# A quarter of each squaring turned instead of multiplied, and softmax reciprocals spread by VectorE, in a graph network on eight cores

## The chip, the cores and the metric

The kernel runs on all eight cores of one Trainium2 chip. Each core holds its own copy of the weights and works on the batch in an order rolled by four, so that its own four graphs come first; there is no exchange between cores. The metric is the device time of the slowest core in microseconds. Before the change the median of three runs is 614.77 us (614.67 to 614.94). All tensors are fp32 but for a mask and a bias row in bf16.

## The reference, cut to what matters

Four blocks of a graph network, each with a residual and a layer norm behind it, on x of 32 graphs x 256 nodes x 128 features and one adjacency matrix of 256 x 256 for all. Two places of it are touched.

The first block begins with the largest eigenvalue of the symmetric matrix `L` (`jnp.linalg.eigvalsh(L)[-1]`), by which the matrix is scaled before it multiplies every graph's features. Then comes attention with four heads of 32 features:

```python
scores = jnp.einsum('bhnd,bhmd->bhnm', q, k) / np.sqrt(hd)
scores = jnp.where(adjacency[None, None] > 0, scores, -1e9)
attn = jax.nn.softmax(scores, axis=-1)
o = jnp.einsum('bhnm,bhmd->bhnd', attn, v)
x2 = _layernorm(x1 + (o.reshape(B, N, D) @ Wo + bo), g2, be2)
```

It goes on with a gelu layer (W1, W2) and a layer norm. The second block has batch norms over all 32 graphs, so every core computes the first block for all 32 graphs; the second block's last part, the third (attention) and the fourth (short LSTMs) are done for the core's own four graphs alone.

## The kernel before, in words

The kernel is written for each engine by hand: `build` (L185 on) holds one body for each of SyncE, GpSimd (POOL), ScalarE (ACT), TensorE (PE) and VectorE (DVE), and semaphores tie them together. Each engine takes its instructions strictly in the order in which its body gives them.

Squarings. The symmetric matrix, scaled, lies in `Pw[0]` as two tiles of 128 rows (`J` = 2) by 256 columns. Fifteen times (`SQUARINGS`) TensorE multiplies the matrix by itself: for each half `m` of the rows it sums two products over `c` in one bank of PSUM (L859), and ScalarE copies both halves to the other of `Pw` (L635). The banks alternate between `Sb` and `Pb`. TensorE begins the next squaring once both halves are copied (`s_sqe`). In squarings 5, 8 and 11 (`NORMALISED`) ScalarE's copy scales by a number which VectorE computes from the diagonal (L1178, L1246, L1247), with a column sum by TensorE between (`total`, L841). Behind each squaring TensorE does one piece of other work (`pre_turn`): the product of two graphs' features with Wc (`times_wc`, L815, four products) or of two graphs with the adjacency matrix (`times_adj`, L828, eight products); ScalarE copies what comes out (`evacuate_pre`, L621 and L625), and GpSimd subtracts (L505). Twice two 256 x 256 matrices are turned ahead of a squaring (`turn_matrix`, L793). After the last one come folded weights (L798 to L804) and the quotient of two sums, the eigenvalue.

Loop over 32 graphs. Below it every engine follows a list (`ORDER_A`) of steps with an offset each; the list is run through once for each two graphs, so that one repeat of it treats two graphs and steps of up to ten neighbouring graphs stand side by side. Names used later: TensorE `S` scores (L924), `P0` to `P3` turn the exponentials of a head (L933), `PV` (L948 and L953), `wo` (L963 to L965), `x2t` (L880), `w1` (L983), `w2` (L992, L994), `agg` (L888), `l1` (L1007). VectorE `S0` to `S3` mask the scores and take the row maximum (L1333), `rec` the reciprocal (L1325), `oT` multiplies (L1342), `st2` and `n2` the second layer norm (L1275, L1278, L1284), `t4` and `u4` later ones (L1373, L1384). ScalarE: exponentials with row sums (L664), copies of the turned ones (L677), `R` (L685), gelu (L695). GpSimd computes the reciprocal roots of the layer norms (`rs2`, L517 and L518).

The division of the softmax is made after the product with V, which stands turned: features on the partitions, nodes on the columns. So `rec` takes the reciprocal of the row sums, 128 nodes x 4 heads x 2 halves in one instruction. TensorE then multiplies, for each head and half, those reciprocals (one column broadcast to 32 columns of weights) by the identity; this gives a bank half whose 32 rows of a head hold the reciprocals along the columns. ScalarE copies that to `Rs`, and VectorE multiplies it with the product.

```python
pt.matmul(Ob[h * HD:(h + 1) * HD, N + j * P:N + (j + 1) * P],
          rinv[par][:, h, j:j + 1].broadcast_to([P, HD]), ident[:], ...)
```

`PV` waits for `dve["rinv"]`; `rec` waits for the exponentials of its graph and for the `PV` of the graph before (the buffers of `rinv` and `rsum` alternate).

Of the kernel before, what the change touches and what calls it, by code (L numbers as in the profile page):

```python
# [16 lines left out]
P = 128  # L17
# [3 lines left out]
N = 256  # L21
J = N // P
D = 128
HEADS = 4
HD = D // HEADS
# [6 lines left out]
NORMALISED = [5, 8, 11]  # L32
# [14 lines left out]
ACT = mybir.ActivationFunctionType  # L47
# [63 lines left out]
def wait(eng, s, v):  # L111

    if v > 0:
        eng.wait_ge(s, v)
# [70 lines left out]
def build(nc, t, out):  # L185

    with ExitStack() as ctx:
        def sb(name, shape, dt=F32, scope=ctx):
            return scope.enter_context(nc.sbuf_tensor(name, shape, dt))

        def sem(name):
            return ctx.enter_context(nc.semaphore(name))

        def sems(prefix, names):
            return {k: sem(f"{prefix}_{k}") for k in names}
# [9 lines left out]
        ident = sb("ident", [P, P])  # L205
        ones = sb("ones", [P, P])

        rows = sb("rows", [P, len(ROWS) * D + 2])
# [59 lines left out]
        inv = sb("inv", [P, REDUCTIONS, 2])  # L268
        deg = sb("deg", [P, 6 * J])

        sa = ExitStack()
        with ExitStack() as sp_:
            eye2 = sb("eye2", [P, J, N], scope=sp_)
            Sym = sb("Sym", [P, J, N], scope=sp_)
            Pw = [sb(f"Pw{i}", [P, J, N], scope=sp_) for i in range(2)]
# [8 lines left out]
        def tiles(name, dt=F32):  # L284
# [6 lines left out]
        V = [tiles(f"V{i}") for i in range(2)]  # L291
        nmax = sb("nmax", [P, HEADS, J], scope=sa)
        rsum = [sb(f"rsum{i}", [P, HEADS, J], scope=sa) for i in range(2)]
        rinv = [sb(f"rinv{i}", [P, HEADS, J], scope=sa) for i in range(2)]
        Ex = [sb(f"Ex{i}", [P, J, N], scope=sa) for i in range(HEADS)]
        Rs = sb("Rs", [P, N], scope=sa)
        oT = sb("oT", [P, N], scope=sa)
# [14 lines left out]
                             for b in range(OWN)] for k in range(4))  # L312
        u5, u6, zT, yT, x6aT, h0T, h1T = ([Hall[:, 0, OWN + 7 * b + k, :] for b in range(OWN)] for k in range(7))
        u5, u6 = ([m.rearrange("p (j d) -> p j d", j=J) for m in k] for k in (u5, u6))
        R2, x6, y, yb, U1, V2t = ([sb(f"{k}_{i}", [P, J, D]) for i in range(OWN)]
                                  for k in ["R2", "x6", "y", "yb", "U1", "V2t"])
# [14 lines left out]
        Hd, Sb, Pb, Wb = bank[0:4], bank[0:2], bank[2:4], bank[4:6]  # L331
        Ob, Hb = bank[6], bank[7]
# [5 lines left out]

        s_adj, s_const, s_eye = sem("s_adj"), sem("s_const"), sem("s_eye")  # L340
        s_sq, s_sqe, s_part, s_tot = sem("s_sq"), sem("s_sqe"), sem("s_part"), sem("s_tot")
        s_deg, s_turned, s_read = sem("s_deg"), sem("s_turned"), sem("s_read")

# [7 lines left out]
        SQUARED = [[J * k + m + 1 + (k >= TURN_AH) + (k >= TURN_G) for m in range(J)] for k in range(SQUARINGS)]  # L351
# [8 lines left out]
        dve = sems("dve", ["e2", "st1", "z1", "e1", "rinv", "oT", "st2", "n2", "st3", "t4", "u4", "st4", "bnH"])  # L360
# [62 lines left out]
        def pre_turn(k):  # L423
            if k == 0 or k % 2:
                return (k + 1) // 2, None
            return None, k // 2 - 1
# [4 lines left out]
        def y_bank(k):  # L431
            return Hb if k < EARLY else Wb[1]

        def u_bank(k):
            return Ob if k < EARLY else Wb[0]
# [178 lines left out]
        def _(a):  # L614
            def evacuate_pre(y=None, u=None):

                if y is not None:
                    a.wait_ge(pre["y"], y + 1)
                    wait(a, pre["wm"], y - 1)
                    wait(a, pre["u"], y - 1)  # L620
                    a.activation(Yt[y % 2][:], y_bank(y)[:].rearrange("p (b j d) -> p b j d", b=2, j=J), ACT.Copy)\  # L621
                     .then_inc(pre["yt"], 1)
                if u is not None:
                    a.wait_ge(pre["u"], u + 1)
                    a.activation(U[:, 2 * u:2 * u + 2], u_bank(u)[:].rearrange("p (b j d) -> p b j d", b=2, j=J),  # L625
                                 ACT.Copy)\
                     .then_inc(pre["U"], 1)

            for k in range(SQUARINGS):
                if k in NORMALISED:  # L630
                    a.wait_ge(s_mats, NORM[k])
                for m in range(J):
                    a.wait_ge(s_sq, SQUARED[k][m])
                    scale = inv[:, NORMALISED.index(k) + 1, 1:2] if k in NORMALISED else 1.0
                    e = a.activation(Pw[(k + 1) % 2][:, m, :], (Sb, Pb)[k % 2][m][:, 0:N], ACT.Copy, scale=scale)  # L635
                e.then_inc(s_sqe, 1)
                y, u = pre_turn(k)
                evacuate_pre(y, u)
            a.wait_ge(s_const, 16 * NLOADS)
# [147 lines left out]
        def _(pt):  # L787
# [16 lines left out]
                    mm = pt.matmul(Pb[0][:, 0:N], ones[:], A_T[:, c, :], start=(c == 0), stop=(c == J - 1))  # L804
                mm.then_inc(pre["fold"], 1)

            def times_wc(k):

                for i, a in enumerate(XT_GROUPS[:-1]):
                    if 2 * k == a:  # L810
                        pt.wait_ge(s_xt[i], 16)
                wait(pt, pre["yt"], k)
                for i in range(2):
                    for j in range(J):
                        mm = pt.matmul(y_bank(k)[:, i * N + j * P:i * N + (j + 1) * P], xT[:, 2 * k + i, j * P:(j + 1) * P],  # L815
                                       w["L0_gnn_Wc"][:], start=True, stop=True)
                mm.then_inc(pre["y"], 1)

            def times_adj(k):

                pt.wait_ge(pre["yt"], k + 1)
                wait(pt, pre["U"], k)
                if k == EARLY:
                    pt.wait_ge(s_read, 1)
                for i in range(2):
                    for j in range(J):
                        for c in range(J):
                            mm = pt.matmul(u_bank(k)[:, i * N + j * P:i * N + (j + 1) * P], A_T[:, c, j * P:(j + 1) * P],  # L828
                                           Yt[k % 2][:, i, c, :], start=(c == 0), stop=(c == J - 1))
                mm.then_inc(pre["u"], 1)  # L830

            def multiply(y, u):
                if y is not None:
                    times_wc(y)
                if u is not None:
                    times_adj(u)

            def total(r, out_, rhs):

# [5 lines left out]
            for k in range(SQUARINGS):  # L845
                src = Pw[k % 2]
                if k == TURN_AH:
                    pt.wait_ge(s_mats, AHAT)
                    turn_matrix(Turned, Ah)
                if k == TURN_G:  # L850
                    pt.wait_ge(s_mats, REFINE)
                    pt.wait_ge(s_turned, 1)
                    turn_matrix(Turned, G)
                if k:
                    pt.wait_ge(s_sqe, k)
                for m in range(J):
                    bk = (Sb, Pb)[k % 2][m]
                    for c in range(J):
                        mm = pt.matmul(bk[:, 0:N], src[:, c, m * P:(m + 1) * P], src[:, c, :],  # L859
                                       start=(c == 0), stop=(c == J - 1))  # L860
                    mm.then_inc(s_sq, 1)
                if k in NORMALISED:
                    r = NORMALISED.index(k) + 1
                    total(r, Tot[:, 0:1], part[:, r, 0:1])
                if k == 0:
                    pt.wait_ge(pre["wc"], 1)
                multiply(*pre_turn(k))

            pt.wait_ge(s_sqe, SQUARINGS)
            folded_weights()  # L870
# [67 lines left out]
            def PV(b, par):  # L938

                for h in range(HEADS):  # L940
                    pt.wait_ge(act_PT[h], b + 1)
                pt.wait_ge(act["v"], b + 1)
                pt.wait_ge(dve["rinv"], b + 1)

                wait(pt, dve["n2"], b)
                for j in range(J):
                    for h in range(HEADS):
                        pt.matmul(Ob[h * HD:(h + 1) * HD, N + j * P:N + (j + 1) * P],  # L948
                                  rinv[par][:, h, j:j + 1].broadcast_to([P, HD]), ident[:], start=True, stop=True,
                                  skip_group_check=True)  # L950
                for k in range(J):
                    for h in range(HEADS):
                        mm = pt.matmul(Ob[h * HD:(h + 1) * HD, 0:N], V[par][:, k, h * HD:(h + 1) * HD],  # L953
                                       PTs[par][:, k, h, :], start=(k == 0), stop=(k == J - 1),
                                       skip_group_check=True)
                mm.then_inc(pe["PV"], 1)
# [182 lines left out]
            for s in range(STREAMS):  # L1139
                pt.wait_ge(L_dve[s]["h"], NU)  # L1140
                pt.wait_ge(L_act[s]["f"], NF)
                for j in range(SB * J):
                    mm = pt.transpose(bank[4 * s + 1][:, j * P:(j + 1) * P],
                                      windows(s, 1, 0)[:, j * P:(j + 1) * P], ident[:])
# [3 lines left out]
        def _(d):  # L1148
# [171 lines left out]
            def rec(b, par):  # L1320

                for h in range(HEADS):
                    d.wait_ge(act_exp[h], b + 1)
                wait(d, pe["PV"], b - 1)
                d.reciprocal(rinv[par][:], rsum[par][:]).then_inc(dve["rinv"], 1)  # L1325

            def S(h):
                def step(b, par):
# [188 lines left out]
            for s in range(STREAMS):  # L1517
# [7 lines left out]
                for j in range(SB * J):  # L1525
                    e = d.bn_aggr(mvE[s][:, j, :], bnE[s][:, j, :])
                    chain(e) if j < SB * J - 1 else e.then_inc(e_["st"], 1)

            for s in range(STREAMS):
                d.wait_ge(e_["rs"], s + 1)  # L1530
                for j in range(SB * J):
                    e = d.tensor_scalar(u7[s][:, j, :], u7[s][:, j, :], mvE[s][:, j, 0:1],
                                        rsE[s][:, j:j + 1], ALU.subtract, ALU.mult)
# [33 lines left out]
```

## Time and profile before

| | |
|---|---|
| Median of three runs | 614.77 us |
| The profiled execution | 615.13 us, its span 613.3 us on the slowest core |
| Spans of the eight cores | 611.4 to 613.3 us, mean granted clock of TensorE 0.986 to 0.989 |
| Squarings with the work beside them | about 10 to 62 us |
| Loop over 32 graphs, attention | first `PV` at 94.7 us, last at 451.2 us |
| Reciprocals `rec` | 32, from 88.2 to 450.5 us |

The profile is of one execution on one core. A line names the engine, the line of the kernel, the operation, and what is written from what; `xN` merges N instructions that follow one another. Each fp32 product stands as two records (two passes), a turn as one. The start of a line is that of its first instruction; the duration of a merged line runs to the modelled end of its last, so that lines of TensorE overlap, and the distance between starts says how long the group held the engine. A bracket at the end of a line gives the idle time before it and the releaser that ended it.

### The profile page before, as it was taken

To read this page: it belongs to the slowest core of one execution; us is meant where nothing else is said; L and a number is where in the kernel's file an instruction comes from. 1 tells how busy PE (TensorE), PEld (TensorE's weight loads), DVE (VectorE), ACT (ScalarE), POOL (GpSimd) and SP (SyncE) were. 2 spreads that over 40 slices of the span, in tenths; PEclk is the share of its full clock that TensorE was granted. 3 is DMA by queue.
4 is the path that set the end of the run, shared out by engine and by line. 5 is a ranking of instruction groups with operands and counts; after the bars stand their busy time and mean duration, and the time that the engine had idled before them with its cause. 6 is when DMAs were issued, how large, how long until landed. Compare 5 with 4: busy or idle time off the path is not lost.

```text
span 613.3 us, 14419 instructions; the slowest of 8 cores (611.4 to 613.3 us)
## 1 busy us (share of the span) xinstructions
PE 565.3 (92%) x4610; PEld 460.2 (75%) x4610; DVE 433.2 (71%) x1758; ACT 425.5 (69%) x1163; POOL 234.4 (38%) x461
## 2 busy tenths in 40 slices
PE   4999799999999999999999999999989998999993
PEld 3989798767877777787787787787668645896882
DVE  5531744888888889989989989987766446473446
ACT  1444366878988988988888888888862772727662
POOL 1222343275365375374374374373254004030111
PEclk9999999999999999999999999999999999899987
DMA  8940000011011011011010010000000000000001
GB/s 250 323 124 0 2 2 2 3 35 35 3 36 35 2 37 34 3 37 27 11 36 23 16 36 16 21 3 1 3 1 2 0 0 1 1 2 1 1 0 35
DMA packets 14011, 18.38 MB, mean 30 GB/s; under 512 B 880, under 2 KB 10864, under 8 KB 13296
## 3 DMA queue, kind: packets, MB, share of 16 engines
q1 hardware_dynamic: 13936, 17.46, 9.9%
q8 instruction: 37, 0.61, 0.4%
q14 instruction: 38, 0.31, 0.2%
HBM read 16.94 MB, written 0.52 MB: 28 GB/s over the span
## 4 chain that ended last, share of the span: by engine, by line
PE 53%; DVE 13%; ACT 6%; issue 4%; POOL 2%; POOLq 0%; DVEq 0%; ACTq 0%
PE bank L933 8%; PE bank L924 5%; PE bank L1032 5%; PE bank L1007 4%; PE bank L994 4%; PE bank L1123 4%; PE bank L888 4%; DVE bnH L1399 2%; PE bank L953 2%; PE bank L875 2%; DVE bank L1333 2%; PE bank L965 2%; PE bank L910 2%; PE bank L911 2%; PE bank L880 2%
## 5 line engine op out<-in xcount | busy, mean ns | idle before, releaser
L664 ACT ACTIVATE Ex<-bank,nmax 128x256 f32<-128x256 f32 x256 | 119.4, 480 | 41.9 <-DVE nmax L1333 41.9
L1333 DVE CUSTOM_DVE_ANT_0 bank<-bank,MaskBias 128x256 f32<-128x256 f32 x256 | 101.4, 450 | 23.5 <-PE bank L924 22.6
L677 ACT ACTIVATE PTs<-bank 128x512 f32<-128x512 f32 x128 | 74.0, 625 | 3.0 <-PE bank L933 2.8
L517 POOL TENSOR_TENSOR ve<-mv,eps 128x2 f32<-128x2 f32 x104 | 21.8, 210 | 141.9 <-DVE mv L1278 141.0
L518 POOL TENSOR_TENSOR rs<-ve,nhalf 128x2 f32<-128x2 f32 x104 | 72.8, 700 | 8.1
L933 PE MATMUL bank<-ident,Ex 128*128 128x128 f32 x512 | 71.4, 275 | 1.5 <-ACT Ex L664 1.5
L933 PEld LDWEIGHTS bank<-ident,Ex 128*128 128x128 f32 x512 | 59.2, 140 | 9.2 <-ACT Ex L664 4.7
L664 ACT ACTIVATION_READ_ACCUMULATOR Ex<-bank,nmax 128x1 f32 x256 | 54.0, 211 | 0.0
L1275 DVE BATCH_NORM_STATS2 bn<-bank 128x6 f32<-128x128 f32 x128 | 31.6, 289 | 18.7 <-PE bank L994 13.7
L505 POOL TENSOR_TENSOR Hall<-rows,Yt 128x512 f32<-128x512 f32 x16 | 20.8, 1299 | 55.0 <-ACT Yt L621 55.0
L924 PE MATMUL bank<-QK 32*128 32x256 f32 x512 | 36.7, 399 | 3.3 <-issue 1.6
L888 PE MATMUL bank<-AhT,Xn 128*128 128x256 f32 x128 | 36.2, 405 | 1.7 <-POOL Xn L566 1.7
L994 PE MATMUL bank<-weights,hT 128*128 128x128 f32 x256 | 37.3, 275 | 0.0
L1333 DVE DVE_READ_ACCUMULATOR2_ANT nmax<- 128x1 f32 x256 | 36.0, 141 | 0.0
L1007 PE MATMUL bank<-aggT,weights 128*128 128x256 f32 x128 | 33.9, 388 | 1.5 <-DVE n L1373 0.4
L924 PEld LDWEIGHTS bank<-QK 32*128 32x128 f32 x512 | 23.9, 184 | 14.5 <-issue 14.0
L1284 DVE TENSOR_SCALAR n<-bank,mv,rs 128x128 f32<-128x128 f32 x64 | 23.2, 404 | 16.0 <-POOL rs L518 16.0
L888 PEld LDWEIGHTS bank<-AhT,Xn 128*128 128x128 f32 x128 | 21.7, 189 | 16.4 <-issue 11.5
L994 PEld LDWEIGHTS bank<-weights,hT 128*128 128x128 f32 x256 | 33.8, 192 | 0.1
L983 PE MATMUL bank<-x2T,weights 128*128 128x256 f32 x128 | 33.1, 381 | 0.8 <-DVE x2T L1359 0.8
L953 PE MATMUL bank<-PTs,V 128*32 128x256 f32 x512 | 33.6, 379 | 0.0
L528 POOL TENSOR_TENSOR rs<-ve,nhalf 128x2 f32<-128x2 f32 x32 | 22.2, 695 | 29.0 <-DVE ve L1300 29.0
(244 smaller groups left out, 1426.2 us busy)
## 6 DMA issues: line engine op xcount, KB each, us to landing
Tring<-in_xT SPq DMA_DIRECT2D x16, 256.0 KB, 3.3
Xring<-in_x SPq DMA_DIRECT2D x16, 256.0 KB, 4.3
Hall<-in_xT SPq DMA_DIRECT2D x1, 2048.0 KB, 18.9
weights<-in_weights SPq DMA_DIRECT2D x1, 1152.0 KB, 10.8
Hall<-in_xT SPq DMA_DIRECT2D x1, 1024.0 KB, 13.4
Wih<-in_L_gnn_WihT SPq DMA_DIRECT2D x1, 1024.0 KB, 21.2
Whh<-in_L_gnn_WhhT SPq DMA_DIRECT2D x1, 1024.0 KB, 23.9
Hall<-in_xT SPq DMA_DIRECT2D x1, 768.0 KB, 8.0
```

The lines of the kernel that those rows point to most:

```text
L518: return g.tensor_tensor(out_, tmp, nhalf[:, 0:n_], ALU.pow)
L664: e = a.activation(Ex[h][:, j, :], Hd[h][:, j * N:(j + 1) * N], ACT.Exp, scale=-1.0, bias=nmax[:, h, j:j + 1], accum_out=rsum[par][:, h, j ...
L677: a.activation(PTs[par][:, :, h, :], Hd[h][:].rearrange("p (k n) -> p k n", k=J), ACT.Copy)\
L888: mm = pt.matmul(bk[:, 0:N], lhs[:, c, :], rhs[:, c, :], start=(c == 0), stop=(c == J - 1))
L924: mm = pt.matmul(Hd[h][:, j * N:(j + 1) * N], heads[:, 0, j * P:(j + 1) * P], heads[:, 1, :], start=True, stop=True)
L933: mm = pt.transpose(Hd[h][:, k * N + j * P:k * N + (j + 1) * P], Ex[h][:, j, k * P:(k + 1) * P], ident[:])
L953: mm = pt.matmul(Ob[h * HD:(h + 1) * HD, 0:N], V[par][:, k, h * HD:(h + 1) * HD], PTs[par][:, k, h, :], start=(k == 0), stop=(k == J - 1), ...
L983: mm = pt.matmul(Wb[par][:, c * N:(c + 1) * N], W1[:, c * P:(c + 1) * P], x2T[b % (2 * KEPT)][:], start=True, stop=True)
L994: mm = pt.matmul(Wb[par][:, j * P:(j + 1) * P], hT[b % KEPT][:, c, j * P:(j + 1) * P], W2[:, c, :], start=False, stop=(c == HC - 1), skip_ ...
L1007: mm = pt.matmul(Wb[par][:, c * N:(c + 1) * N], V1[:, c * P:(c + 1) * P], aggT[par][:], start=True, stop=True)
L1275: chain(d.bn_stats(bn[k][:, j, :], u[:, j, :]))
L1333: e = d.tensor_tensor_reduce(o, o, MaskBias[:, j, :], -1.0, LARGEST, ALU.add, ALU.min, nmax[:, h, j:j + 1])
```

## The change

Squarings that aren't normalised: the lower left quarter of the product, 128 x 128, isn't multiplied. TensorE's product for the second row half covers only the right 128 columns. The order of the loops turns around: both row halves of `c` = 0 first, then both of `c` = 1; the first two products wait for the first row half of the matrix (new semaphore `s_upper`), the others for the whole of it. ScalarE copies the first row half and signals, then the right quarter of the second one; TensorE turns the upper right quarter from SBUF by its identity into the first 128 columns of the first half's bank (`mirrored`), in the middle of the piece of other work that stands behind the squaring, and signals `s_low`; ScalarE copies it to the lower left. Normalised squarings are multiplied whole, in the new order of loops.

Attention: `rinv` gets the shape 128 x 2 x 4 x 32. VectorE's reciprocal reads each sum 32 times and writes 256 columns. TensorE turns it with two transposes in place of the eight products.

```diff
-        rinv = [sb(f"rinv{i}", [P, HEADS, J], scope=sa) for i in range(2)]
+        rinv = [sb(f"rinv{i}", [P, J, HEADS, HD], scope=sa) for i in range(2)]
@@ ScalarE
-                for m in range(J):
-                    a.wait_ge(s_sq, SQUARED[k][m])
-                    scale = inv[:, NORMALISED.index(k) + 1, 1:2] if k in NORMALISED else 1.0
-                    e = a.activation(Pw[(k + 1) % 2][:, m, :], (Sb, Pb)[k % 2][m][:, 0:N], ACT.Copy, scale=scale)
-                e.then_inc(s_sqe, 1)
+                into, rows = Pw[(k + 1) % 2], (Sb, Pb)[k % 2]
+                scale = inv[:, NORMALISED.index(k) + 1, 1:2] if k in NORMALISED else 1.0
+                a.wait_ge(s_sq, SQUARED[k][0])
+                a.activation(into[:, 0, :], rows[0][:, 0:N], ACT.Copy, scale=scale).then_inc(s_upper, 1)
+                a.wait_ge(s_sq, SQUARED[k][1])
+                if k in NORMALISED:
+                    a.activation(into[:, 1, :], rows[1][:, 0:N], ACT.Copy, scale=scale).then_inc(s_sqe, 1)
+                else:
+                    a.activation(into[:, 1, P:N], rows[1][:, P:N], ACT.Copy)
+                    a.wait_ge(s_low, sum(i not in NORMALISED for i in range(k + 1)))
+                    a.activation(into[:, 1, 0:P], rows[0][:, 0:P], ACT.Copy).then_inc(s_sqe, 1)
@@ TensorE
+            def mirrored(k):
+
+                pt.wait_ge(s_upper, k + 1)
+                pt.transpose((Sb, Pb)[k % 2][0][:, 0:P], Pw[(k + 1) % 2][:, 0, P:N], ident[:]).then_inc(s_low, 1)
...
+                        if between and (i, j) == (1, 1):
+                            between()
...
+                        if between and (i, j) == (1, 0):
+                            between()
...
-                if k:
-                    pt.wait_ge(s_sqe, k)
-                for m in range(J):
-                    bk = (Sb, Pb)[k % 2][m]
-                    for c in range(J):
-                        mm = pt.matmul(bk[:, 0:N], src[:, c, m * P:(m + 1) * P], src[:, c, :],
+                rows = (Sb, Pb)[k % 2]
+                left = [0, 0 if k in NORMALISED else P]
+                for c in range(J):
+                    if k:
+                        pt.wait_ge(s_upper if c == 0 else s_sqe, k)
+                    for m in range(J):
+                        mm = pt.matmul(rows[m][:, left[m]:N], src[:, c, m * P:(m + 1) * P], src[:, c, left[m]:N],
                                        start=(c == 0), stop=(c == J - 1))
-                    mm.then_inc(s_sq, 1)
+                        if c == J - 1:
+                            mm.then_inc(s_sq, 1)
...
-                multiply(*pre_turn(k))
+                if k in NORMALISED:
+                    multiply(*pre_turn(k))
+                else:
+                    multiply(*pre_turn(k), lambda: mirrored(k))
@@ PV on TensorE
                 for j in range(J):
-                    for h in range(HEADS):
-                        pt.matmul(Ob[h * HD:(h + 1) * HD, N + j * P:N + (j + 1) * P],
-                                  rinv[par][:, h, j:j + 1].broadcast_to([P, HD]), ident[:], start=True, stop=True,
-                                  skip_group_check=True)
+                    pt.transpose(Ob[:, N + j * P:N + (j + 1) * P], rinv[par][:, j].rearrange("p h d -> p (h d)"),
+                                 ident[:])
@@ rec on VectorE
-                d.reciprocal(rinv[par][:], rsum[par][:]).then_inc(dve["rinv"], 1)
+                sums = rsum[par][:].rearrange("p h j -> p j h").unsqueeze(3)
+                d.reciprocal(rinv[par][:], sums.broadcast_to([P, J, HEADS, HD])).then_inc(dve["rinv"], 1)
```

The first `between` stands in `times_wc` (ahead of the last of its four products), the second in `times_adj` (in its middle).

## Rows read from the trace of the kernel before

**Rows 1.** The page: busy time of the engines; VectorE in 40 slices, in tenths

```profile
PE 565.3 (92%) x4610; PEld 460.2 (75%) x4610; DVE 433.2 (71%) x1758; ACT 425.5 (69%) x1163; POOL 234.4 (38%) x461
...
DVE  5531744888888889989989989987766446473446
```

**Rows 2.** The page: the chain that ended last, share of the span by engine

```profile
PE 53%; DVE 13%; ACT 6%; issue 4%; POOL 2%; POOLq 0%; DVEq 0%; ACTq 0%
```

**Rows 3.** Windows: one repeat; busy us by engine (instructions), granted clock, DMA

```profile
235.87:259.05 23.18, 22.55 (x214) 18.11 (x213) 20.57 (x93) 19.96 (x60) 11.92 (x24) 1.00 0.10 24
```

**Rows 4.** Waits of VectorE, of ScalarE, 143 to 375 us: total, times, longest

```profile
DVE n L1284 <- POOL rs L518: 9.8, 10, 1.3
DVE bn L1275 <- PE bank L994: 6.1, 10, 1.0
DVE bank L1333 <- PE bank L924: 5.6, 10, 0.6
...
ACT Ex L664 <- DVE nmax L1333: 24.8, 20, 1.7
```

**Rows 5.** Groups of VectorE by shape (busy us, mean ns); `rec` alone (min/median/max ns)

```profile
L1325 DVE RECIPROCAL rinv<-rsum 128x8 f32<-128x8 f32 x32 | 6.3, 197 | 0.7 <-ACT Ex L664 0.4 <-issue 0.3
L1466 DVE RECIPROCAL rinv<-rsum 128x2 f32<-128x2 f32 x4 | 0.6, 155 | 0.0
L1246 DVE RECIPROCAL inv<-bank 128x1 f32<-128x1 f32 x3 | 0.5, 168 | 6.3 <-PE bank L841 6.3
L1195 DVE TENSOR_TENSOR bl<-cols 128x16 f32<-128x16 f32 x1 | 0.2, 159 | 0.0
L1342 DVE TENSOR_TENSOR oT<-bank,Rs 128x256 f32<-128x256 f32 x32 | 13.4, 418 | 0.8 <-ACT Rs L685 0.8
...
L1325 DVE RECIPROCAL rinv<-rsum x32: 189/198/204, 88.2 to 450.5; 128x8 f32<-128x8 f32 x32
```

**Rows 6.** Timeline of VectorE in the repeat of rows 3: start, us, what

```profile
242.25 0.20 DVE L1325 RECIPROCAL rinv<-rsum 128x8 f32<-128x8 f32 x1
...
244.25 0.43 DVE L1333 CUSTOM_DVE_ANT_0 bank<-bank,MaskBias 128x256 f32<-128x256 f32 x1 [0.63 <-PE bank L924]
...
250.53 0.19 DVE L1325 RECIPROCAL rinv<-rsum 128x8 f32<-128x8 f32 x1
...
252.13 0.73 DVE L1284 TENSOR_SCALAR n<-bank,mv,rs 128x128 f32<-128x128 f32 x2 [0.94 <-POOL rs L518]
```

**Rows 7.** Timeline of TensorE in the same repeat

```profile
240.52 1.47 PE L933 MATMUL bank<-ident,Ex 128*128 128x128 f32 x12
...
244.49 0.64 PE L948 MATMUL bank<-ident,rinv 128*32 128x128 f32 x16
244.94 1.05 PE L953 MATMUL bank<-PTs,V 128*32 128x256 f32 x16
```

**Rows 8.** Timeline of TensorE in the squarings

```profile
21.68 1.89 PE L859 MATMUL bank<-Pw 128*128 128x256 f32 x8
23.41 1.05 PE L815 MATMUL bank<-weights,Hall 128*128 128x128 f32 x8
24.30 1.89 PE L859 MATMUL bank<-Pw 128*128 128x256 f32 x8
```

**Rows 9.** Timeline of ScalarE in the same squaring

```profile
22.75 0.38 ACT L635 ACTIVATE Pw<-bank 128x256 f32<-128x256 f32 x1 [0.27 <-PE bank L859]
```

**Rows 10.** Timeline of TensorE behind the first and the last normalised squaring

```profile
31.54 0.66 PE L793 MATMUL bank<-ident,Ah 128*128 128x128 f32 x4 [0.72 <-DVE Ah L1214]
...
51.81 1.99 PE L859 MATMUL bank<-Pw 128*128 128x256 f32 x8 [0.33 <-ACT Pw L635]
```

**Rows 11.** Timeline of TensorE: the first squaring and the start of the second

```profile
9.84 3.78 PE L859 MATMUL bank<-Pw 128*128 128x256 f32 x8 [1.56 <-DVE Pw L1167]
...
15.12 2.32 PE L859 MATMUL bank<-Pw 128*128 128x256 f32 x8
```

More of the change, by code:

```diff
@@ L340, in build @@
         s_adj, s_const, s_eye = sem("s_adj"), sem("s_const"), sem("s_eye")
+        s_upper, s_low = sem("s_upper"), sem("s_low")
         s_sq, s_sqe, s_part, s_tot = sem("s_sq"), sem("s_sqe"), sem("s_part"), sem("s_tot")
@@ L805, in folded_weights, with times_wc @@
                 mm.then_inc(pre["fold"], 1)
-            def times_wc(k):
+            def mirrored(k):
+                pt.wait_ge(s_upper, k + 1)
+                pt.transpose((Sb, Pb)[k % 2][0][:, 0:P], Pw[(k + 1) % 2][:, 0, P:N], ident[:]).then_inc(s_low, 1)
+            def times_wc(k, between=None):
                 for i, a in enumerate(XT_GROUPS[:-1]):
@@ L817, in times_wc, with times_adj @@
                 mm.then_inc(pre["y"], 1)
-            def times_adj(k):
+            def times_adj(k, between=None):
                 pt.wait_ge(pre["yt"], k + 1)
@@ L830, in times_adj, with multiply @@
                 mm.then_inc(pre["u"], 1)
-            def multiply(y, u):
+            def multiply(y, u, between=None):
                 if y is not None:
-                    times_wc(y)
+                    times_wc(y, between)
                 if u is not None:
-                    times_adj(u)
+                    times_adj(u, between)
             def total(r, out_, rhs):
```

## The prediction

> **What bounds the kernel now.** I read the page's busy line and slices first [rows 1]: TensorE is busy 92% of the span, VectorE 71%, but the share is no answer, because the change touches two stages with different limits: the matrix squarings (from 9.84 us on [rows 11]) and the attention loop (its reciprocals stand at 88.2 to 450.5 us [rows 5], where VectorE's slices stand at 8 and 9 tenths). The chain of waits [rows 2] gives 53% to TensorE, 13% to VectorE.
>
> For the loop I took a window as long as one repeat of the written order, two batches in 23.18 us [rows 3]: TensorE 22.55 us busy, VectorE 20.57, ScalarE 19.96. VectorE is idle for only 2.6 us of it. The view of waits over ten such repeats (143 to 375 us) says what ends that idle time [rows 4]: POOL's rstd ahead of the second layer norm, 9.8 us in 10 times (0.98 a repeat); TensorE's W2 product, 6.1 (0.61 a repeat); TensorE's scores, 5.6 (0.56 a repeat). So VectorE can take about 2 us more a repeat at the very best before it alone sets the pace. In the squarings the timeline shows TensorE issuing one group right behind another [rows 8]: a squaring, then two batches of the product prepared beside it.
>
> **Part 1, the squarings.** A squaring is eight passes of 256 columns (each fp32 product shows as two records), 21.68 to 23.41: 0.216 us a pass; the eight passes of 128 columns behind it run 23.41 to 24.30: 0.111 us [rows 8]. In a squaring that isn't normalised the change makes four of the eight passes 128 wide: 4 x (0.216 - 0.111) = 0.42 us less. It adds one turn: twelve turns take 1.47 us in the loop [rows 7], so 0.12 at most. Net 0.30 us of TensorE.
>
> Does the new hand-over hide? ScalarE's first copy starts 22.75, 1.07 after the squaring's start, that is 0.21 behind its fourth pass; it takes 0.38 [rows 9]. In the new order row 0 is done after four wide and two narrow passes, 1.09 us; copy from 1.30 to 1.68; TensorE sees it some 0.2 later, 1.88. The turn stands ahead of the last Wc product, at (four wide, four narrow passes) 1.31 + 0.67 = 1.98, so it waits for nothing. Its result is there 0.33 later, 2.31; the last copy is at most a 128x256 one, 0.38, to 2.69; signal 0.2, 2.89. By then TensorE has issued the last Wc product (to 2.32) and begins the next squaring's first half, which asks only for row 0 and lasts 0.65 (to 2.97). Slack 0.08 us, and 0.2 if the narrow copies take less than a wide one; beside an adjacency product, twice as long, about 0.5 more. The queue behind the waiting ScalarE copy holds one 0.6 us evacuation, due at TensorE only after the whole next squaring.
>
> Sum: eleven squarings x 0.30 = 3.3. The first one runs at half rate (3.78 us for its eight passes, next squaring at 15.12 [rows 11]): 0.6. After the last normalised squaring TensorE waited 0.33 us for ScalarE's second copy [rows 10]; it now waits for the first only: 0.3. The normalised one at 27.8 gains nothing, TensorE waits 0.72 us there for VectorE's matrix [rows 10]. In all **4.2 us saved**; bounds 0 (hand-over late everywhere) and 5.3 (the turn free: 11 x 0.12 more), and -1.5 below, if each of fifteen hand-overs came 0.1 late.
>
> **Part 2, TensorE's share of the spread.** Sixteen passes with 32 columns of weights go from 244.49 to 244.94, 0.45 us [rows 7]; two turns are 0.24. Saved 0.21 us a batch, if TensorE sets the pace there.
>
> **Part 3, VectorE's reciprocal.** It grows from 128x8 to 128x256 outputs and inputs read 32 times over. That is the dear part, and no row shows it at that size. From above by rows: 128x8 takes 197 ns (32 of them), 128x2 155 ns: 42 ns for six elements, 7.0 ns each, so 155 + 254 x 7.0 = 1.93 us. Against the 128x1 form, 168 ns, it is 29 ns for seven, 4.1 ns each: 1.22 us. And the slowest of the 32, 204 ns, makes it 8.2 ns each: 2.23 us. A plain operation of 128x16 takes 159 ns, so the extra isn't the columns [rows 5]. From below: any 128x256 operation, 418 ns. I take 1.93, since the form with two elements reads SBUF as this one does while the 128x1 form reads PSUM. The increase is 1.93 - 0.20 = 1.73 us a batch, 3.47 a repeat.
>
> What is late next? In the repeat at 236 us one reciprocal stands at 242.25 ahead of two small steps of the layer norm and then the scores' mask, which waited 0.63 us for TensorE until 244.25; the other at 250.53, ahead of the step that waited 0.94 us for POOL until 252.13 [rows 6]. Both waits are ended by work that stands earlier in the order and doesn't hang on this very reciprocal, so they swallow part of it: on average 0.56 + 0.98 = 1.54 us. The third wait, 0.61 for the W2 product, stays: it is fed by VectorE's masks through ScalarE's exponentials and gelu, which are late by the same amount. A repeat grows by 3.47 - 1.54 = 1.93 us, to 25.1. Queued behind the reciprocal on VectorE are the masks, for which ScalarE already waits 24.8 us in those ten repeats [rows 4]; TensorE's own wait for the reciprocal adds nothing: 244.49 - 242.25 leaves 2.24 us, and 1.93 plus a signal of 0.2 just fits. With VectorE as the bound the 0.21 of part 2 is worth nothing. There are 16 pairs of batches; in the first, VectorE is only 4 tenths busy [rows 1] and hides it. 15 x 1.93 = **29.0 us added**. Bounds: 15 x (2 x 1.02 - 1.54) = 7.5 with 1.22 us, 15 x (2 x 2.03 - 1.54) = 37.8 with 2.23, and below, with 418 ns, nothing added and part 2's gain kept.
>
> **Sum**, against the profiled execution's 615.1 us (span 613.3 and 1.8 around it): 615.1 - 4.2 + 29.0 = 639.9. That execution took 0.36 us more than the median of the runs, so 639.5.
>
> **Rivals.**
> - *The reciprocal streams like the others* (418 ns). For it: every plain operation in the trace does; against it, the 42 ns. The 0.22 more vanishes in waits of 1.54 a repeat, and TensorE's 0.42 a repeat counts by half to all, 3.2 to 6.3 us: 614.8 - 4.2 - 3.2 to 6.3, that is 604 to 607, faster; 606. It decides from about 0.97 us (1.54/2 + 0.20) downward. The Trainium skill (Vector Engine (DVE) Microarchitecture Reference, Measured stream behaviour) has built-in one-source operations go at 1.04 ns a column, which would be this case if reciprocal counts among them.
> - *The waits don't swallow anything*: TensorE and POOL, late themselves, end them as late as before. 15 x 3.47 = 52: 614.8 - 4.2 + 52 = 663. For it: POOL's rstd waits for a statistic that VectorE writes; against: that statistic is written ahead of the second reciprocal.
> - *The hand-over in the squarings is late* by 0.3, so that part 1 gives nothing but the first squaring's and the last hand-over's 0.9: 642.9. For it: slack of only 0.08 beside a Wc product.
>
> **How the numbers follow.** The forecast 0.62, streaming reciprocal 0.20, no swallowing 0.10, late hand-over 0.08. The likeliest case alone runs from 618 (1.22 us) to 648 (2.23). The range reaches into the fast case, which holds 0.20, and stops short of the 663: 606 to 652. Faster by over 0.2% (1.2 us, about what can be told from no change) holds the streaming case and a sliver of the forecast's low end, 0.21; within it 0.02; slower 0.77.
>
> **What would show it.** The reciprocal's own row: about 1.9 us at 128x256, 32 times. A repeat of 25 us instead of 23.2, with the waits for POOL's rstd and for the scores gone from VectorE's list and TensorE's busy share lower in the loop. In the squarings: L859's successor with passes of two widths, groups 2.3 us apart beside Wc instead of 2.62, and the fold some 4 us earlier. I am wrong if the reciprocal takes under 1 us, or if VectorE keeps those waits although it is longer.

## The result and the profile after

The changed kernel takes **627.77 us** (median of 6 runs, 626.11 to 631.44) against 615.1 us of the kernel before (6 runs): ratio 1.021, 95% interval 1.0177 to 1.0243. The direction was forecast, the size was not: +12.7 us came, +24.7 was said. In some runs a pair of cores shows a granted clock of about 0.81 over most of the last 90 us and is 5 to 8 us longer; so beside the ratios stands the median span over all cores with a mean granted clock of at least 0.98 (called the median of its cores from here on): 622.9 us after, 612.1 to 612.5 before, **+10.4 to +10.8**.

The page of the profiled execution after (626.37 us, span 624.6): busy times, VectorE's slices, the chain, and the reciprocal's group.

```profile
PE 561.4 (90%) x4174; PEld 452.3 (72%) x4174; DVE 475.9 (76%) x1758; ACT 425.8 (68%) x1175; POOL 234.1 (37%) x461
...
DVE  5623477999899999999999999998966446573446
...
PE 40%; DVE 25%; issue 17%; ACT 9%; POOL 8%; DVEq 0%; POOLq 0%; ACTq 0%
...
L1345 DVE RECIPROCAL rinv<-rsum 128x256 f32<-128x256 f32 x32 | 55.9, 1746 | 0.7 <-ACT Ex L671 0.4
```

Beside [rows 1, 2]: VectorE has nines where it had eights and nines, 43 us more busy time, and 25% of the chain instead of 13%; TensorE falls from 53% to 40%. The reciprocal takes 1.75 us (197 ns in [rows 5]).

Two repeats of the loop after, as windows (columns as in [rows 3]):

```profile
219.00:243.14 24.14, 22.43 (x186) 17.68 (x185) 23.20 (x94) 19.97 (x60) 11.87 (x25) 1.00 0.08 24
243.14:267.28 24.14, 22.41 (x186) 17.65 (x185) 23.19 (x93) 19.96 (x60) 11.58 (x25) 1.00 0.08 23
```

What VectorE, TensorE and ScalarE waited for after, from 145 to 385 us, ten repeats (columns as in [rows 4]):

```profile
DVE bn L1294 <- PE bank L1013: 5.5, 10, 1.0
DVE x2T L1379 <- PE bank L901: 0.4, 2, 0.2
...
PE bank L909 <- DVE x2T L1379: 7.1, 10, 0.8
PE bank L982 <- DVE oT L1362: 4.1, 8, 0.5
...
ACT Ex L671 <- DVE nmax L1353: 34.5, 20, 2.6
```

A repeat is 24.14 us long instead of 23.18, not 25.1. VectorE is busy 23.2 of it. Its waits for POOL's rstd (9.8) and for the scores (5.6) are gone, the one for the W2 product has stayed. Now the others wait for VectorE: TensorE 11.2 us in these ten repeats instead of 3.0, ScalarE 34.5 instead of 24.8.

The squarings after, TensorE (start, us, what):

```profile
19.21 1.47 PE L876 MATMUL bank<-Pw 128*128 128x256 f32 x8
20.52 0.83 PE L829 MATMUL bank<-weights,Hall 128*128 128x128 f32 x6
21.19 0.27 PE L817 MATMUL bank<-ident,Pw 128*128 128x128 f32 x1
21.30 0.39 PE L829 MATMUL bank<-weights,Hall 128*128 128x128 f32 x2
21.52 1.47 PE L876 MATMUL bank<-Pw 128*128 128x256 f32 x8
...
44.16 1.89 PE L876 MATMUL bank<-Pw 128*128 128x256 f32 x8
...
47.12 1.57 PE L876 MATMUL bank<-Pw 128*128 128x256 f32 x8
...
55.95 0.39 PE L805 MATMUL bank<-weights 128*128 128x128 f32 x2
```

A stage with a Wc product is 2.31 us long (19.21 to 21.52; 2.62 in [rows 8]), and no bracket of a wait stands in it: the hand-over hides. The normalised squaring at 44.16 is the last of its kind, and the wait of 0.33 us behind it [rows 10] is gone at 47.12. The folded weights begin at 55.95.

**Where the time went.** I split the span of each of the eight profiled cores at its first and its last reciprocal. From the first to the last: 362.1 to 362.6 us before, 375.9 to 376.0 after: +13.7. From the span's start to the first: median 87.9 before, 84.2 after, -3.7 (the first squaring, ahead of which nothing was changed, began at 9.0 us before and at 9.6 after, in the median). From the last to the end: median 161.7 before, 163.3 after, +1.6; the last reciprocal stands on the path, as `PV` behind it now begins 2.00 us after the reciprocal's start instead of 0.67. Together +11.6, as much as the median of the eight spans has grown (612.0 to 623.6).

### The profile page after: what moved, and what is told of

The parts are those of the page before. It is cut to its first block, busy times and chain, and to the rows that moved or that the text cites. A ratio compares the mean times of both kernels' runs of the same rounds, so it can differ in the third digit from the quotient of the medians.

```text
span 624.6 us, 13559 instructions; the slowest of 8 cores (621.6 to 624.6 us)
## 1 busy us (share of the span) xinstructions
PE 561.4 (90%) x4174; PEld 452.3 (72%) x4174; DVE 475.9 (76%) x1758; ACT 425.8 (68%) x1175; POOL 234.1 (37%) x461
## 4 chain that ended last, share of the span: by engine, by line
PE 40%; DVE 25%; issue 17%; ACT 9%; POOL 8%; DVEq 0%; POOLq 0%; ACTq 0%
PE bank L1051 4%; PE bank L844 4%; PE bank L1142 4%; ACT Ex L671 4%; PE bank L876 3%; DVE bn L1294 3%; DVE rinv L1345 3%; PE bank L984 2%; POOL rs L519 2%; DVE bank L1353 2%; PE bank L1013 2%; DVE bnH L1419 2%; PE bank L954 2%; PE bank L829 2%; PE bank L909 2%
## 5 line engine op out<-in xcount | busy, mean ns | idle before, releaser
L518 POOL TENSOR_TENSOR ve<-mv,eps 128x2 f32<-128x2 f32 x104 | 20.2, 194 | 139.4 <-DVE mv L1297 138.6
L1345 DVE RECIPROCAL rinv<-rsum 128x256 f32<-128x256 f32 x32 | 55.9, 1746 | 0.7 <-ACT Ex L671 0.4
L909 PE MATMUL bank<-AhT,Xn 128*128 128x256 f32 x128 | 36.4, 408 | 10.8 <-DVE x2T L1379 10.0
L945 PEld LDWEIGHTS bank<-QK 32*128 32x128 f32 x512 | 23.9, 184 | 14.3 <-issue 13.8
## 6 DMA issues: line engine op xcount, KB each, us to landing
Hall<-in_xT SPq DMA_DIRECT2D x1, 1024.0 KB, 14.7
Whh<-in_L_gnn_WhhT SPq DMA_DIRECT2D x1, 1024.0 KB, 25.1
Hall<-in_xT SPq DMA_DIRECT2D x1, 768.0 KB, 10.8
```

The costliest lines, as they stand in the source:

```text
L909: mm = pt.matmul(bk[:, 0:N], lhs[:, c, :], rhs[:, c, :], start=(c == 0), stop=(c == J - 1))
L945: mm = pt.matmul(Hd[h][:, j * N:(j + 1) * N], heads[:, 0, j * P:(j + 1) * P], heads[:, 1, :], start=True, stop=True)
L1345: d.reciprocal(rinv[par][:], sums.broadcast_to([P, J, HEADS, HD])).then_inc(dve["rinv"], 1)
```

## The experiments

My theory: VectorE's occupied time sets the loop; the squarings' gain arrives in full; the turn on TensorE is worth nothing there. Rivals: that TensorE or the later `rinv` has a share in the loss; that any time added on VectorE costs the same. A repeat is taken over eleven of them, from a reciprocal near 150 us to one near 405 us; it is 23.16 us before and 24.14 after.

**One part at a time.** `e1_squarings` is the change without its attention part, `e2_spread` the attention part alone.

```diff
 e1_squarings, against the changed kernel
-d.reciprocal(rinv[par][:], sums.broadcast_to([P, J, HEADS, HD]))
+d.reciprocal(rinv[par][:], rsum[par][:])
...
-pt.transpose(Ob[:, N + j * P:N + (j + 1) * P], ...)
+for h in range(HEADS): pt.matmul(Ob[h * HD:(h + 1) * HD, ...], rinv[par][:, h, j:j + 1].broadcast_to([P, HD]), ident[:], ...)
```

> Only the squarings of the change; the softmax part as before. Theory (the squarings save what their timeline shows, 46.4 us in place of 51.7 to the folded weights, and the loop loses only by the long reciprocal): a repeat of the loop stays 23.2 us, total 615 - 5 = 609 to 611. Rival (the squarings' gain is lost again behind them, for example to waits of the loop's ramp): 613 to 615, with the first reciprocal early and the last one not.

> Only the spread reciprocals and their turn; the squarings as before. Theory: the repeat is 24.1 us as in the changed kernel, total 615 + 15 to 18 = 630 to 633. Rival (the two parts hurt each other, for example by the earlier start): less than 625.

Measured: e1 607.45 us in the median of its cores, 4.65 below the kernel before (the ratio of the times is 0.9966, 0.9913 to 1.002), a repeat of 23.17 us. e2 628.4 us, +16.3 (1.0281, 1.0192 to 1.037), a repeat of 24.14. The sum, +11.65, is near what the whole change adds: the parts add, and the whole loss is the attention part's. VectorE's waits in the loop of e1:

```profile
DVE n L1305 <- POOL rs L519: 9.8, 10, 1.3
DVE bank L1354 <- PE bank L945: 5.8, 11, 0.6
DVE bn L1296 <- PE bank L1015: 5.5, 10, 1.0
```

They are those of [rows 4]: the squarings change nothing in the loop.

**The reciprocal's price by itself.** `e4_probe` is the kernel before with reciprocals of nine widths on VectorE beside the squarings, then one that reads 8 elements 32 times each, and a copy of the same form (cut; the pairs behind them are left out here).

```diff
+for n_ in [1, 2, 4, 8, 16, 32, 64, 128, 256]:
+    link(d.reciprocal(probe[:, 0:n_], X...[:, 0:n_]))
+link(d.reciprocal(probe[:, 0:256]..., few.unsqueeze(2).broadcast_to([P, 8, 32])))
+link(d.tensor_copy(probe[:, 0:256]..., few.unsqueeze(2).broadcast_to([P, 8, 32])))
```

> The kernel before with single reciprocals of 1, 2, 4, ... 256 elements, one of 8 elements read 32 times, a copy of the same, and pairs of 64 and of 256 without a wait between, all in VectorE's idle stretch ahead of the last squaring's end. Theory (a fixed part and about 6.25 ns an element, as 197 ns at 8 and 1746 ns at 256 in the loop say): 16 elements 0.25, 64 0.55, 128 0.95, 256 1.75 us, read once or 32 times alike; the copy 0.35 to 0.43. Rival (the broadcast read is the dear part): 256 elements read once take under 1 us and only the one read 32 times takes 1.75.

Its groups (busy us, mean ns of one); L1260 is the reciprocal and L1261 the copy that read 8 elements 32 times:

```profile
L1258 DVE RECIPROCAL probe<-X 128x256 f32<-128x256 f32 x1 | 1.8, 1753 | 0.0
L1260 DVE RECIPROCAL probe<-X 128x256 f32<-128x256 f32 x1 | 1.8, 1753 | 0.0
...
L1258 DVE RECIPROCAL probe<-X 128x32 f32<-128x32 f32 x1 | 0.4, 353 | 0.0
L1261 DVE COPY probe<-X 128x256 f32<-128x256 f32 x1 | 0.3, 293 | 0.0
...
L1258 DVE RECIPROCAL probe<-X 128x8 f32<-128x8 f32 x1 | 0.2, 204 | 0.0
L1258 DVE RECIPROCAL probe<-X 128x4 f32<-128x4 f32 x1 | 0.2, 178 | 0.0
L1258 DVE RECIPROCAL probe<-X 128x2 f32<-128x2 f32 x1 | 0.2, 166 | 0.0
L1258 DVE RECIPROCAL probe<-X 128x1 f32<-128x1 f32 x1 | 0.2, 164 | 0.0
```

(1753 - 353) / 224 = 6.25 ns an element. Reading each element 32 times costs nothing. Only from one to two elements does the time hardly move (164 and 166 ns); from two to eight it grows by (204 - 166) / 6 = 6.3 ns an element, so here, in one place and one after another, the small rows give the slope of the large ones.

**Spread behind a short reciprocal.** `e3_copy`, against the changed kernel, keeps the turn but makes the reciprocal short, and lets a copy spread it.

```diff
+link(d.reciprocal(rshort[:], rsum[par][:]))
+d.tensor_copy(rinv[par][:], short.broadcast_to([P, J, HEADS, HD])).then_inc(dve["rinv"], 1)
```

> The changed kernel, but the reciprocal is taken of 128x8 as before and a VectorE copy spreads it to 128x256; TensorE turns it with two transposes as in the change. Theory (VectorE's time is the whole loss): the copy is at most 0.43 us and a wait of about 0.1 on the small reciprocal, 0.5 a batch, 1.0 a repeat, which the waits of 1.54 a repeat swallow; repeat 23.2 or less by up to 0.4, total 604 to 611. Rival (the turn or TensorE's late start on it is the loss): repeat near 24.1, total above 620.

The groups of the two instructions in e3:

```profile
L1347 DVE COPY rinv<-rshort 128x256 f32<-128x256 f32 x32 | 10.4, 324 | 1.1
L1345 DVE RECIPROCAL rshort<-rsum 128x8 f32<-128x8 f32 x32 | 6.3, 197 | 0.4 <-ACT Ex L672 0.4
```

VectorE's waits in e3, 145 to 385 us:

```profile
DVE n L1304 <- POOL rs L520: 6.9, 10, 0.9
DVE bn L1295 <- PE bank L1014: 5.5, 10, 1.0
DVE bank L1355 <- PE bank L946: 2.1, 8, 0.3
```

Measured: 607.9 us, ratio 0.9919 (0.9869 to 0.9969), a repeat of 23.18. The copies vanish in the two waits, which shrink from 9.8 and 5.8 to 6.9 and 2.1. So it is the division of each of 256 elements that costs, not the spreading. This version is faster than both kernels; the median of its cores is within half a microsecond of that of e1, which has the old spreading by eight products.

**Is TensorE's shorter step worth anything?** `e8_turnonly` has the squarings, the short reciprocal as in e1, and the two turns, which read a constant tile: the division by the row sums is left out.

```diff
-pt.transpose(Ob[:, ...], rinv[par][:, j].rearrange("p h d -> p (h d)"), ident[:])
+pt.transpose(Ob[:, ...], AhT[:, j, 0:P], ident[:])
```

> The new squarings; reciprocals of 128x8 as before, but TensorE turns a constant tile twice in place of spreading them with eight products: the division is left out, only the time of TensorE's shorter step is seen, at no cost for VectorE. Theory (TensorE's 0.21 us a batch is hidden, as the copy variant had it and came out like the squarings alone): repeat 23.2, total 609 to 612. Rival (TensorE holds the loop, 53% of the chain, and in the copy variant VectorE's copy ate its gain): repeat 22.8 to 23.0, total 604 to 607.

Measured: 606.9 us, 0.55 below e1; a repeat of 23.16, VectorE's three waits 9.8, 5.8 and 5.5 us as in e1. The two turns hold TensorE for 0.31 to 0.37 us, 0.33 in the median, from their start to that of the product with V; the eight products of e1 hold it for 0.46. So the step is 0.13 us shorter a batch, not the 0.21 that the prediction counted. Had TensorE set the pace, 15 x 0.26 = 3.9 us would have come, and 0.55 did. TensorE's large share of the chain [rows 2] did not make this shorter step shorten the loop.

**How much VectorE can take.** `e5_dose1` and `e6_dose3` are e1 with additions behind the short reciprocal, one a batch (expected at 0.61 us) or three (at 1.56 in all). `e9_idle224` and `e10_idle128` have a second reciprocal there, whose result nobody reads.

```diff
 e5_dose1, against e1_squarings (e6_dose3: three, of 512, 512 and 256 columns)
+chain(d.tensor_tensor(dose[:, 0:512], AhT...[:, 0:512], GT...[:, 0:512], ALU.add))
 e9_idle224, against e1_squarings (e10_idle128: 16 in place of 28)
+chain(d.reciprocal(dose[:], sums.broadcast_to([P, J, HEADS, 28])))
```

> The new squarings with the old softmax part, and behind each batch's reciprocal one more VectorE addition of 128x512 (about 0.61 us, its result unused). Theory (the loop has waits of 1.54 us a repeat that swallow what VectorE does more at these two places): 2 x 0.61 = 1.2 is swallowed, the repeat stays 23.2 us and the total that of the new squarings alone, 609 to 612, with VectorE's waits for POOL's rstd and the scores down to about 0.3 a repeat. Rival (VectorE's chain is already the bound): repeat 24.4, total about 628.

> As the kernel before it, with additions of 128x512, 128x512 and 128x256 behind each reciprocal, 1.56 us, as much as the long reciprocal adds (1.55). TensorE gets its reciprocals early and spreads them with its eight products. Theory (it is VectorE's occupied time and nothing else): repeat 24.1 us as in the changed kernel, total 624 to 628. Rivals: the late reciprocal or TensorE's turn takes part in the loss, then the repeat is 23.6 or less; or the long reciprocal hides start-up times behind it that three short additions don't, then the repeat is 24.5 or more.

> The squarings of the change, the old short reciprocal and the old eight spreading products; behind each short reciprocal VectorE runs a second reciprocal of 128x224 elements whose result nobody reads. By the probe it takes 224 x 6.25 + 150 = 1.55 us, exactly what the changed kernel's reciprocal added over the short one (1.75 - 0.20). Theory A (only the time that VectorE is occupied by one long instruction counts; neither the later rinv nor the turn on TensorE plays a part): a repeat of 24.1 to 24.2 us, as in the changed kernel, the waits for POOL's rstd and for the scores gone, POOL's steps at their usual length, some 16 us above the kernel with the new squarings alone, so about 624 us. Rival B (a later rinv, or the turn, is part of the changed kernel's loss): a repeat under 23.9 us. Rival C (any added VectorE work slows POOL, as the two-operand additions did): a repeat of 24.6 us, POOL's rs2 step at 0.6 us.

> As the run with the unread reciprocal of 128x224, with 128x128: 128 x 6.25 + 150 = 0.95 us a batch, 1.90 a repeat. Theory A (VectorE can take about 2.1 us more a repeat: waits of 1.54 for POOL and the scores, and 0.5 of start-up of the instructions behind a long one): a repeat of 23.2 to 23.3 us, the two waits nearly gone, about 610 us. Rival B (the waits swallow only about 1.0 a repeat, as when the two-operand addition was added): a repeat of 23.8 us or more, 620 us. Rival D (a wait falls only with the reciprocal ahead of it, not with its twin: 0.94 and 0.56 swallowed, nothing more): 23.5 to 23.6 us.

What each adds to VectorE, from the end of the short reciprocal to the end of what stands behind it (it starts 0.08 before the short one's end, so the second reciprocals add 1.42 and 0.82 us, the additions 0.56 and 1.50), two batches to a repeat:

| kernel | added a repeat | repeat | grown by | taken up | median of cores |
|---|---|---|---|---|---|
| e10, unread 128x128 | 1.64 | 23.32 | 0.15 | 1.49 | 608.9 |
| e9, unread 128x224 | 2.84 | 23.97 | 0.80 | 2.04 | 620.5 |
| the change, 128x256 | 3.10 | 24.14 | 0.97 | 2.13 | 622.9 |
| e5, one addition | 1.12 | 23.57 | 0.41 | 0.71 | 613.5 |
| e6, three additions | 2.99 | 24.68 | 1.52 | 1.47 | 629.75 |

(The ratios: e5 1.0032, 0.9981 to 1.0084; e6 1.0368, 1.0308 to 1.0428; e9 1.0149, 1.0122 to 1.0177; e10 1.0052, 1.0032 to 1.0071.)

Of e10's 1.64 us 1.49 are taken up, and in most of its repeats nearly all (see below); of the longer reciprocals 2.0 to 2.1, and what is beyond goes into the repeat. e10 hit its first theory. e9 came out at 23.97, between the bands of theory A (24.1) and rival B (23.9). I had taken its addition as 1.55 us; with 1.42 the change's 24.14 would become 24.14 - 0.26 = 23.88 if only occupied time counts, and 23.97 is above that, not below. The remaining 0.09 stands in three of the eleven repeats: from about 250 to 323 us they last 24.30, 24.17 and 24.58 us, on all eight cores alike, where the other eight last 23.7 to 23.9. In the first of them VectorE stands idle for 0.4 us with no wait shown ("issue" in the waits of e9 below), in the third one `u4` step takes 0.83 us where 0.34 is usual. The same three repeats are longer in e10 (23.66, 23.39, 23.80 where most last 23.20) and in e5; why stays open. Without them e9 lies within 0.05 of what occupied time alone gives, so a late `rinv` and the turn have no share in the loss that these rows show.

The additions missed my expectation: e5 was to vanish and cost 0.41, e6 cost half as much again as the long reciprocal of nearly the same length. VectorE's waits in the loop of e5, and then of e9:

```profile
DVE n L1306 <- POOL rs L520: 9.8, 10, 1.3
DVE bn L1297 <- PE bank L1016: 5.5, 10, 1.0
```

```profile
DVE bn L1297 <- PE bank L1016: 5.5, 10, 1.0
DVE x2T L1383 <- PE bank L902: 0.6, 2, 0.3
DVE bn L1297 <- issue: 0.4, 1, 0.4
```

In e5 the wait for POOL's rstd stands at 9.8 us as if VectorE had no more to do. The timeline of e5, VectorE and then POOL, shows what ends it:

```profile
248.81 0.19 DVE L1347 RECIPROCAL rinv<-rsum 128x8 f32<-128x8 f32 x1
248.92 0.63 DVE L1348 TENSOR_TENSOR dose<-AhT,GT 128x512 f32<-128x512 f32 x1
...
250.93 0.73 DVE L1306 TENSOR_SCALAR n<-bank,mv,rs 128x128 f32<-128x128 f32 x2 [0.94 <-POOL rs L520]
...
248.20 1.52 POOL L568 TENSOR_SCALAR Xn<-u,nmu,rs 128x128 f32<-128x128 f32 x2
249.69 0.35 POOL L519 TENSOR_TENSOR ve<-mv,eps 128x2 f32<-128x2 f32 x1
250.12 0.70 POOL L520 TENSOR_TENSOR rs<-ve,nhalf 128x2 f32<-128x2 f32 x1
```

The same POOL steps in e9:

```profile
225.93 1.02 POOL L568 TENSOR_SCALAR Xn<-u,nmu,rs 128x128 f32<-128x128 f32 x2
226.92 0.19 POOL L519 TENSOR_TENSOR ve<-mv,eps 128x2 f32<-128x2 f32 x1
```

While VectorE adds (248.92 to 249.55), POOL's `Xn` runs, and takes 1.52 us instead of 1.02; POOL's rstd behind it is late by the same half microsecond as VectorE is, and the wait between them stays as long as it was. In e6 it is `ve` too that stretches, to 0.62. So these doses measured VectorE's time and a slower POOL together. The Trainium skill (GPSIMD Engine Reference, Specifications) says that GpSimd's SBUF interfaces are shared with VectorE and contended by instructions with two SBUF inputs; the trace agrees by these rows: the addition has two, the reciprocal one.

**The new order alone.** `e7_order` has the softmax part as before and multiplies every squaring whole, without turns, in the new order of loops and with the early start.

```diff
-left = [0, 0 if k in NORMALISED else P]
+left = [0, 0]
...
-multiply(*pre_turn(k), lambda: mirrored(k))
+multiply(*pre_turn(k))
```

> The new order of loops in the squarings and the early start on the first row half, but all products whole and no quarter turned; the softmax part as before. Theory (the squarings are bound by TensorE's passes): only the wait of 0.33 behind the last normalised squaring goes, fold 0.3 to 0.6 earlier than before, total 614 to 615. Rival (the early start is where the gain comes from): fold 2 us earlier or more, total 613 or less.

Measured: 611.7 us (ratio 1.0021, 0.9969 to 1.0073), a repeat of 23.16. From the third squaring to the folded weights every core takes 43.02 us, against 43.39 before and 39.95 after (40.21 on one core): of these 3.44 us the new order gives 0.37, all of it behind the last normalised squaring, as its theory said, and the smaller product the rest. The first two squarings are left out of this, as they differ from core to core by more than the order could give: together 6.8 to 8.3 us before and 6.8 to 8.2 here. From the first squaring on, the order gives nothing that shows (50.83 us in the median of the cores against 50.76).

## Why the prediction was right or wrong

- **Part 1, -4.2 us forecast**: the size held, 4.1 in the median of the eight cores, from the first squaring to the folded weights (50.76 to 46.62 us); the whole time of e1 fell by 4.65. Ten plain squarings gave 0.31 each on every core (0.30 forecast), the last normalised hand-over 0.37 (0.33 was its wait [rows 10]), the normalised ones nothing, as said. The first two squarings, forecast at 0.6 + 0.3 = 0.9, gave 0.7 in the median, but this term is a matter of chance: passes of 0.4 us and more, twice the usual time, stand there for a while [rows 11], and the two squarings together took 6.8 to 8.3 us on the cores before and 6.1 to 7.6 after. The slowest core of each execution, by which the profile goes, would give 51.71 to 46.41, 5.3 us, with 1.2 of that scatter in it. The granted clock is shown as 1.00 in that stretch, so the profile does not say why.
- **The hand-over**: it hides, as forecast. The rival "hand-over late" (0.08 of the chance) falls by the rows at 19.21 to 21.52.
- **Part 2, TensorE's turns, worth nothing with VectorE as the bound**: nothing contradicts it in the change, where TensorE's waits for VectorE grew. The saving itself was taken too large, 0.21 us a batch where 0.13 was measured. e8 shows that it is worth next to nothing also with the short reciprocal, where the prediction's fast rival counted 3.2 to 6.3 us.
- **Part 3, the reciprocal, 1.93 us**: 1.75 measured. The step that failed is the slope, 7.0 ns an element from 128x2 to 128x8: the two rows are instructions of two places in the kernel, 42 ns apart, where the probe, in one place, has 38 ns between these sizes (166 and 204), 6.3 ns an element, and 6.25 from 32 to 256. A difference of 4 ns over six elements became 0.17 us over 254. Why the 128x2 of the kernel's tail takes 155 ns and not 166, no run shows. Two batches, fifteen repeats: 2 x 0.18 x 15 = 5.4 us of the miss.
- **What the waits swallow, 1.54 us a repeat**: the mechanism was right, the size too small; this is the step with the larger share of the miss. Both named waits vanished entirely and the third stayed, as forecast (the three together 21.5 us in ten repeats before, 5.5 after: 1.60 a repeat less). But 2.13 us were taken up. Most of the rest is on VectorE itself, and the prediction had no term for it: its busy time grew by 23.20 - 20.57 = 2.63 us a repeat, while the two reciprocals grew by 3.10, so the other instructions hold it for some 0.5 us less. By the timelines half of that comes with the vanished waits: an instruction that had waited now begins 0.08 us before the one ahead of it ends, at two masks and at `n2`. The other half is `u` (L1293 before, L1312 after), behind one of the two reciprocals, and less of it `t4`, behind the other. `u` stands twice in a repeat; its groups over ten repeats, before and after (busy us, mean ns), then the one behind the reciprocal with POOL's `ve`, before and after:

```profile
L1293 DVE SCALAR_TENSOR_TENSOR u<-Hall,cs 128x256 f32<-128x256 f32 x20 | 10.4, 518 | 0.0
L1312 DVE SCALAR_TENSOR_TENSOR u<-Hall,cs 128x256 f32<-128x256 f32 x20 | 8.5, 427 | 0.0
```

```profile
250.64 0.56 DVE L1293 SCALAR_TENSOR_TENSOR u<-Hall,cs 128x256 f32<-128x256 f32 x1
250.90 0.35 POOL L517 TENSOR_TENSOR ve<-mv,eps 128x2 f32<-128x2 f32 x1
...
253.83 0.38 DVE L1312 SCALAR_TENSOR_TENSOR u<-Hall,cs 128x256 f32<-128x256 f32 x1
...
252.53 0.19 POOL L518 TENSOR_TENSOR ve<-mv,eps 128x2 f32<-128x2 f32 x1
```

  `u` gives 0.18 us a repeat. Why it is shorter is not shown. Its beginning may be worked off while the long reciprocal still runs; or it is no longer slowed by POOL: before, `ve` stands beside it and is long itself, after, `ve` is done before `u` begins. No run separates the two. (2.13 - 1.54) x 15 = 8.9 us of the miss. Against it stands a term that I left out: the last batch's reciprocal on the path to the end, +1.6.
- **The sum**: -4.2 + 29.0 was forecast. The loop gave 13.7 and its end 1.6, so 15.3 for 29.0; e2, with parts 2 and 3 alone, 16.3. The two mis-sized terms, 5.4 and 8.9, leave 14.7 of the 29.0; the last 1.0 is that the first repeats of the loop grew by 0.7 us, not by 0.97. The rival "waits swallow nothing" (663 us) falls; nearest to what came was the forecast's own low side, between the bounds of 1.22 and 1.93 us for the reciprocal.

## What to carry to other kernels

Price an operation that is dear per element from rows of one place that lie far apart in size: between small rows of different places a few nanoseconds are enough to spoil the slope. And let it work on as few elements as there are, spreading its result with a copy or on another engine. Compare a stage on all cores before reading a gain from the slowest one of each execution. What this engine could take without delay was its waits for work that doesn't hang on it plus the time by which its other instructions then became shorter, and that room must be measured with the same kind of instruction, as one that slows the neighbour moves the wait along with itself. A large share of the chain of waits does not say that shortening a step of that engine shortens the time, as e8 shows.

## What the runs showed of the hardware that was not expected

- VectorE's fp32 reciprocal takes 6.25 ns an element over the whole range from 32 to 256 (353 to 1753 ns); a copy of the same 256 elements takes 293 ns. The Trainium skill (Vector Engine (DVE) Microarchitecture Reference, Measured stream behaviour) has built-in one-source operations scale by 1.04 ns a column; the reciprocal does not follow that, its 6.25 ns are six times as much, and the copy was measured at one size only, so its own slope is not shown.
- Reading one element 32 times over costs VectorE's reciprocal nothing: 1753 ns with and without.
- Beside VectorE's additions of two SBUF operands POOL's `Xn` took 1.52 us (e5) and `ve` 0.62 (e6); beside the longer reciprocal of e9 1.02 and 0.19.
- The first two squarings, TensorE's first dense stretch, took 6.8 to 8.3 us on the eight cores of one execution of the kernel before, with the granted clock shown as 1.00 over the first six us of it wherever it was read (five cores); the thirteen behind them took 43.38 or 43.39 on each.
